# A vision block's last stretch on one core: batch 3's attention moved ahead of batch 2's routing and of most dispatch, and rows written where they stay

### What is the reference?

```python
h = einsum('bhid,oi,od->bho', x, weighted_sum, weight)
h = h + attention(layernorm(h))        # 13 nearest keys, softmax with relative bias, projection
xn2 = layernorm(h)
grouped = xn2.reshape(B, L // 32, 32, d)
logits = einsum('bgtd,des->bgtes', grouped, controller) + tie          # tie grows by row
perm = (logits == max(logits, axis=-3)).astype(x.dtype)                # one row of a group per expert
dispatched = einsum('bgtd,bgtes->bgesd', grouped, perm)
inner = relu(einsum('bgesd,desf->bgesf', dispatched, f1) + bias)
intermediate = einsum('bgesf,esfd->bgesd', inner, f2)
out = h + einsum('bgesd,bgtes->bgtd', intermediate, perm)
```

### What was edited?

Rows behind attention go straight to h and their norm straight to xn2; h2 and the two ScalarE copies per batch are gone, and a second buffer of two spread permutations takes h2's place. Behind batch 3's keys the value products of tiles 0 and 1 come ahead of the second half of the queries, and all four score tiles follow at once. Batch 2's second norm moves behind batch 3's row sums, its transpose and routing product into batch 3's output projections, and its tie, maximum and pick behind batch 3's second norm. Dispatch 0 starts behind the first attention transpose instead of behind the first probabilities, and the last `turn_perms` and batch 3's transpose move back with it.

```diff
 # TensorE, batch 2's round of the loop and behind it
-                wide(1, jw + 1)
-                for t in range(TILES):
-                    value_rows(t, j2 + 6, j3 + 6)
-                turn_xn(b, ja + 3 if b < 2 else L01 - 1, xn2_ready)
-                scores(b + 1, jw + 2, (0, 1,))
-                route(b, after(PREP, ja + 4 if b < 2 else L01), j2 + 8)
-                scores(b + 1, jw + 2, (2,))
-            scores(3, LW - 1, (3,))
+                if b < 2:
+                    ...                       # as before
+            value_rows(0, L2 - 2, L3 - 2)
+            value_rows(1, L2 - 2, L3 - 2)
+            wide(1, LW - 2)
+            value_rows(2, L2 - 2, L3 - 2)
+            value_rows(3, L2 - 2, L3 - 2)
+            scores(3, LW - 1, (0, 1, 2, 3))
 # TensorE, the last stretch
             turn_probs(3, 0, L01)
-            dispatch(0)
             turn_probs(3, 1, L01)
             last_values(0)
-            dispatch(1)
             turn_probs(3, 2, L01)
             last_values(1)
             turn_probs(3, 3, L01)
             last_values(2)
             turn_att(3, 0, L2)
+            dispatch(0)
+            last_values(3)
+            turn_att(3, 1, L2)
+            out_proj(3, 0, L2, L3)
+            turn_xn2(2, XN2_TURN)
+            turn_att(3, 2, L2)
+            out_proj(3, 1, L2, L3)
+            dispatch(1)
+            turn_att(3, 3, L2)
+            out_proj(3, 2, L2, L3)
             dispatch(2)
-            last_values(3)
-            out_proj(3, 0, L2, L3)
-            turn_att(3, 1, L2)
+            out_proj(3, 3, L2, L3)
             dispatch(3)
-            turn_perms(2, 0, PREP[0] + L01 + 2)
-            out_proj(3, 1, L2, L3)
-            turn_att(3, 2, L2)
+            route(2, after(XN2_TURN, 1), L2 + 4)
             dispatch(4)
-            out_proj(3, 2, L2, L3)
-            turn_att(3, 3, L2)
             dispatch(5)
-            out_proj(3, 3, L2, L3)
+            turn_perms(2, 0, PREP[0] + L01 + 3)
             dispatch(6)
+            turn_xn2(3, XN_TURN)
             dispatch(7)
             dispatch(8)
-            pe.wait_ge(xn2_ready, 4 * BATCH)
-            for i in range(2):
-                turn4(i, XN_TURN[i], [xn2[:, t, i * P:(i + 1) * P] for t in range(NT - TILES, NT)])
+            route(3, after(XN_TURN, 1), L2 + 5)
             dispatch(9)
-            route(3, after(XN_TURN, 1), L2 + 4)
             dispatch(10)
             dispatch(11)
 # VectorE, behind batch 3's residual
             variance(3, stat2, stat2_done, mean_var2, aggr2_done, var_eps2, eps2_added)
             spread_perm(7)
-            spread_perm(8)
             second_norm(3)
-            spread_perm(9)
-            spread_perm(10)
+            route_ties(L2 + 4)
+            route_max(2)
+            route_pick(2)
             take_xn(high_in(3))
-            spread_perm(11)
-            route_ties(L2 + 4)
+            for t in range(8, 11):
+                spread_perm(t)
+            route_ties(L2 + 5)
             route_max(3)
             route_pick(3)
+            spread_perm(11)
             for t in range(NT - TILES, NT):
                 spread_perm(t)
 # VectorE, spread_perm and residual
-                if t >= 2:
-                    dve.wait_ge(filled[dispatch_bank(t - 2, 1)], dispatch_job(t - 2) + 1)
+                if t >= 4:
+                    dve.wait_ge(filled[dispatch_bank(t - 4, 1)], dispatch_job(t - 4) + 1)
-                row = h2[:, t, :] if b is not BATCH - 1 else h[:, 4 * b + t, :]
+                row = h[:, 4 * b + t, :]
 # VectorE, ahead of batch 3's row maxima
-                if b == 2:
-                    spread_perm(0)
-                    spread_perm(1)
+            spread_perm(0)
+            spread_perm(1)
+            value_rows(2, L2 - 2, L3 - 2)
+            value_rows(3, L2 - 2, L3 - 2)
+            spread_perm(2)
+            spread_perm(3)
 # VectorE, batch 3's row maxima to its first residuals
-            row_maxima(3, 1, LW - 1)
-            route_ties(L2 - 1)
-            row_maxima(3, 2, LW - 1)
-            row_maxima(3, 3, LW - 1)
+            for t in range(TILES):
+                row_maxima(3, t, LW - 1)
             row_sums(3, 0)
-            spread_perm(2)
             row_sums(3, 1)
-            route_max(2)
-            route_pick(2)
             last_odds(0)
             row_sums(3, 2)
             last_odds(1)
+            row_sums(3, 3)
+            second_norm(2)
+            last_odds(2)
             turned(3, 0, L2)
-            spread_perm(3)
-            row_sums(3, 3)
-            last_odds(2)
+            last_odds(3)
+            residual(3, 0, L3)
             turned(3, 1, L2)
-            residual(3, 0, L3)
             spread_perm(4)
-            last_odds(3)
+            take_xn(high_in(3) - 1)
+            residual(3, 1, L3)
             turned(3, 2, L2)
 # ScalarE, each of batches 0 to 2
-                nc.scalar.copy(batch_of(xn2, b), xn[:, :, :]).then_inc(xn2_kept, 1)
-                nc.scalar.copy(batch_of(h, b), h2[:, :, :]).then_inc(h2_kept, 1)
 # GpSimd, the last stretch
-            row_parts(4)
             last_scale(0)
-            row_parts(5)
             last_scale(1)
+            row_parts(4)
             last_scale(2)
-            row_parts(6)
             last_scale(3)
-            row_parts(7)
+            row_parts(5)
+            row_parts(6)
```

More of the change, by code:

```diff
@@ L124, in build @@
         h1 = place("h1", TILES, C)
-        h2 = place("h2", TILES, C)
+        perm_more = place("perm_more", 2, 4, P, dt=F32R)
         xn = place("xn", TILES, C)
@@ L205, in build @@
         att_high_done, proj_high_done = sem("att_high_done"), sem("proj_high_done")
-        h2_kept, stat2_done, aggr2_done, eps2_added, rstd2_ready = (sem(n) for n in ("h2_kept", "stat2_done", "aggr2_done", "eps2_added", "rstd2_ready"))
-        xn2_ready, xn2_kept = sem("xn2_ready"), sem("xn2_kept")
+        stat2_done, aggr2_done, eps2_added, rstd2_ready = (sem(n) for n in ("stat2_done", "aggr2_done", "eps2_added", "rstd2_ready"))
+        xn2_ready = sem("xn2_ready")
         tied, gmax_done = sem("tied"), sem("gmax_done")
@@ L230, in build @@
         L01, L2, L3, LW = jobs_in(BATCH - 1)
[L231 to L234, removed]
+        L2 -= 1
+        PERM_TURN = L01 - 1
+        XN2_TURN = (PREP[0] + L01 + 2, PREP[1] + L01 + 2)
+        XN_TURN = (PREP[0] + L01 + 4, PREP[1] + L01 + 3)
+        END0, END1, END2, END3 = XN_TURN[0] + 1, XN_TURN[1] + 1, L2 + 6, L3 + 4
         ALONE = 6
@@ L239, in dispatch_bank, with spread @@
             return (6 if t < ALONE or t % 2 else 4) + half
+        def spread(t):
+            return (perm_bd if t % 4 < 2 else perm_more)[:, t % 2, :, :]
         def dispatch_job(t):
@@ L348, in _ @@
                                  f2_d.rearrange("(g j q a f) d -> j a q f g d", j=2, q=4, a=2, g=8)[j // 2, j % 2, q4]).then_inc(f2_loaded, 16)
-            sp.wait_ge(copied[2], L2 + 5)
-            sp.wait_ge(h2_kept, BATCH - 1)
+            sp.wait_ge(copied[2], L2 + 6)
             load_f1(f1_late, (2, 3))
@@ L406, in token_products, with turn_xn, turn_xn2 @@
                                            for k in range(8)]).then_inc(filled[i], 1)
-            def turn_xn(b, j01, ready):
-                pe.wait_ge(ready, 4 * (b + 1))
+            def turn_xn(b, j01):
+                pe.wait_ge(xn_ready, 4 * (b + 1))
                 for i in range(2):
                     turn4(i, PREP[i] + j01, [xn[:, t, i * P:(i + 1) * P] for t in range(TILES)])
+            def turn_xn2(b, jobs):
+                pe.wait_ge(xn2_ready, 4 * (b + 1))
+                for i in range(2):
+                    turn4(i, jobs[i], [xn2[:, t, i * P:(i + 1) * P] for t in range(4 * b, 4 * b + 4)])
             def wide_first(r, rows_high, jobs, jw):
@@ L486, in turn_perms @@
             def turn_perms(b, i, job):
-                pe.wait_ge(copied[2], jobs_in(b)[1] + 9)
+                pe.wait_ge(copied[2], jobs_in(b)[1] + 9 if b < 2 else L2 + 5)
                 turn4(i, job, [permT[:, t * P:(t + 1) * P] for t in range(4 * b, 4 * b + 4)])
@@ L589, in _ @@
                 values(b, 3, ja, jw)
-                turn_xn(b + 1, ja + 2, xn_ready)
+                turn_xn(b + 1, ja + 2)
                 turn_att(b, 2, j2a)
@@ L601, in _ @@
                 wide(0, jw + 1)
-                wide(1, jw + 1)
-                for t in range(TILES):
-                    value_rows(t, j2 + 6, j3 + 6)
-                turn_xn(b, ja + 3 if b < 2 else L01 - 1, xn2_ready)
-                scores(b + 1, jw + 2, (0, 1,))
-                route(b, after(PREP, ja + 4 if b < 2 else L01), j2 + 8)
-                scores(b + 1, jw + 2, (2,))
-            scores(3, LW - 1, (3,))
+                if b < 2:
+                    wide(1, jw + 1)
+                    for t in range(TILES):
+                        value_rows(t, j2 + 6, j3 + 6)
+                    turn_xn2(b, after(PREP, ja + 3))
+                    scores(b + 1, jw + 2, (0, 1,))
```

(114 more changed lines are left out.)

### Where does the old version spend its time?

The page is one execution under the profiler, slowest core; times in us unless marked ns, Lnnn a source line. Parts: engine busy times, 40 slices in busy tenths (PEclk is TensorE's granted clock), DMA queues, the critical chain, the costliest instruction groups (busy, mean ns, idle before and its releaser), DMA issues.

```text
span 265.7 us, 7637 instructions
## 1 busy us (share of the span) xinstructions
PE 242.1 (91%) x3145; PEld 206.6 (78%) x3145; DVE 181.9 (68%) x403; ACT 128.5 (48%) x243; POOL 78.3 (29%) x97
## 2 busy tenths in 40 slices
PE   2899859999999999999999999999866888989995
PEld 2899549998887899888799888878545677986662
DVE  4656713687947867966788777896897455766764
ACT  2553640445554454636435555578563433663331
POOL 8702014113520031450113387355496000000000
PEclk9999997999999999999999999999999999999999
DMA  6904975941034942005900713933999800001222
GB/s 179 356 10 129 263 147 144 214 144 65 2 79 129 195 156 81 4 19 139 159 3 2 273 47 89 191 43 70 188 194 192 305 7 5 2 2 62 83 95 82
DMA packets 35961, 30.23 MB, mean 114 GB/s; under 512 B 21288, under 2 KB 31832, under 8 KB 35928
## 3 DMA queue, kind: packets, MB, share of 16 engines
q1 hardware_dynamic: 35160, 29.72, 46.2%
q10 hardware_dynamic: 768, 0.04, 0.2%
HBM read 23.34 MB, written 4.35 MB: 104 GB/s over the span
## 4 chain that ended last, share of the span: by engine, by line
PE 72%; DVE 9%; SPq 7%; DMA 7%; issue 3%; POOL 1%; ACT 1%; ACTq 0%
PE bank L380 22%; PE bank L370 18%; PE bank L693 6%; PE bank L467 5%; PE bank L449 4%; SPq L308 4%; PE bank L725 3%; DMA bias_tab<-tab_scratch 3%; PE bank L674 3%; DMA p_bias<-L_attn_proj_b 2%; PE bank L499 2%; DVE xn L1007 2%; PE bank L619 2%; PE bank L481 2%; PE bank L504 1%
## 5 line engine op out<-in xcount | busy, mean ns | idle before, releaser
L1352 POOL TENSOR_TENSOR score<-score,row_max 128x512 f32<-128x512 f32 x16 | 16.8, 1052 | 61.7 <-DVE row_max L1036 61.7
L982 DVE TENSOR_TENSOR xT_low<-bank,xT_high 128x512 fp32r<-128x512 f32 x32 | 20.6, 686 | 14.9 <-ACT xT_high L770 14.8
L770 ACT CAST xT_high<-bank 128x512 fp32r<-128x512 f32 x32 | 17.4, 594 | 21.0 <-PE bank L370 21.0
L923 ACT COPY dispT<-bank 128x512 f32<-128x512 f32 x30 | 16.0, 598 | 7.7 <-PE bank L620 7.5
L791 ACT COPY h<-bank 128x256 f32<-128x256 f32 x16 | 6.0, 374 | 25.2 <-DVE stat L992 25.2
L370 PE MATMUL bank<-ident,x_sb 128*128 128x128 f32 x128 | 17.1, 276 | 0.1
L1025 DVE TENSOR_TENSOR v_sb<-bank,v_bias 128x256 f32<-128x256 f32 x16 | 6.4, 422 | 15.3 <-PE bank L380 8.2
L1302 DVE COPY mixed<-bank 128x512 f32<-128x512 f32 x16 | 11.1, 692 | 8.5 <-PE bank L370 8.5
L766 ACT COPY mixed<-bank 128x512 f32<-128x512 f32 x16 | 9.4, 586 | 15.4 <-PE bank L370 15.4
L693 PE MATMUL bank<-inner_bd,f_sb 64*128 64x128 f32 x256 | 15.4, 275 | 1.2 <-issue 1.2
L370 PE MATMUL bank<-ident,interT_a 128*128 128x128 f32 x64 | 15.6, 285 | 0.9 <-DVE interT_b L745 0.9
(11 more groups left out here) (155 smaller groups left out, 643.5 us busy)
## 6 DMA issues: line engine op xcount, KB each, us to landing
x_sb<-x SPq DMA_DIRECT2D x16, 512.0 KB, 5.4
f_sb<-L_ffn_f SPq DMA_DIRECT2D x16, 256.0 KB, 10.3
v_bd<-v_scratch SPq DMA_DIRECT2D x16, 136.0 KB, 4.4
k_bd<-kT SPq DMA_DIRECT2D x16, 128.0 KB, 2.6
v_scratch<-v_sb SPq DMA_DIRECT2D x8, 256.0 KB, 2.2
f_early<-L_ffn_f SPq DMA_DIRECT2D x4, 512.0 KB, 5.3
f_late<-L_ffn_f SPq DMA_DIRECT2D x4, 512.0 KB, 6.1
out<-y_sb SPq DMA_DIRECT2D x16, 128.0 KB, 1.7
```

Of the source, the lines that this page charges most:

```text
L770: nc.scalar.copy(dst, bank[i][:, :]).then_inc(high_done[i] if done is None else done, 1)
L923: nc.scalar.copy(dispT[:, half, :, 4 * t:4 * t + 4], bank[k].rearrange("p (c e) -> p e c", c=4)).then_inc(copied[k], 1)
L982: nc.vector.tensor_tensor(dst, bank[i][:, :], high_part.bitcast(F32), ALU.subtract).then_inc(copied[i], 1)
L1352: nc.gpsimd.tensor_tensor(rows, rows, row_max[:, t, :].unsqueeze(2).broadcast_to([P, 16, KEYS]), ALU.subtract).then_inc(shifted, 1)
```

### How fast was the old version?

| what | value |
|---|---|
| time, median of 3 | 265.86 us |
| the profiled execution's own time / its span | 267.47 / 265.7 us |
| PE busy | 242.1 us, 91% |
| DVE busy | 181.9 us, 68% |
| ACT busy | 128.5 us, 48% |
| POOL busy | 78.3 us, 29% |
| window 160 to 185 us: PE, DVE, ACT, POOL busy | 24.49, 20.52, 17.08, 13.22 us |
| window 192.24 to 196.87 us: PE, DVE, ACT, POOL busy | 2.39, 4.25, 2.97, 3.78 us |
| window 196.87 to 203.93 us: PE, DVE, ACT, POOL busy | 5.46, 5.97, 3.76, 5.39 us |
| window 203.93 to 210.7 us: PE, DVE, ACT, POOL busy | 4.86, 4.06, 3.57, 1.05 us |

### What was expected?

Between 160 and 210.7 us a latency chain through batch 3's attention, norm, routing and last dispatches, not a full engine, sets the end. Terms -4 + 3.4 + 1.5 + 1.5 - 0.5 = +1.9, taken as +1.3: 267.2 us, range 264.0 to 269.8.

### Faster or slower?

Change in run time: +2.8%.

The kernel after takes 273.89 us (272.98 to 274.69, 4 runs) against 265.74 us for the one before (264.9 to 267.26, 4 runs): a ratio of 1.0277, 95% interval 1.022 to 1.0334. It is slower by 8.15 us of the medians. The two profiled executions differ by 7.2 us of span (272.9 and 265.7 us).

A forecast was written before the change was run, and what follows sets the result against it.

The forecast's parts named there:

- Attention 4 us shorter: Batch 3's attention part, 168.87 to 192.24 us before: its last residual was to come about 4 us earlier in all.
- The first part of the term: Batch 3's attention: row maxima about 1.3 us earlier, as batch 2's norm, low parts, tie, maximum and pick leave its front.
- fewer dispatches between tiles: Batch 3's attention: fewer dispatches between its tiles, with the earlier row maxima, bring the last residual about 4 us earlier.
- Norm to pick 4.9 us longer (3.4 + 1.5): Second norm's end to batch 3's pick: low parts some 3.4 us later, dispatch 8 with its spread 1.5 us more.
- the second term: Between batch 3's low parts and pick: dispatch 8 with its spread ahead of the routing product, 1.5 us more.
- Pick to expert products 1.0 us longer (1.5 - 0.5): Behind batch 3's pick: spread 11 and dispatch 11 before the last permutation transpose cost about 1.5 us; spread buffers return 0.5.
- The 0.5 us to be had from four spread buffers: At the end of the routing part: four spread buffers were to give back 0.5 us.
- Some of it may overlap.: Whole latency chain: some of the +1.9 us sum may overlap, so +1.3 us was taken.
- Straight writes give nothing: ScalarE copies removed in batches 0 to 2 lie off the latency chain, as TensorE is full there; given nothing.
- The other side: attention 7 us shorter, and a faster norm: Attention shrinks 7 us, its tiles not waiting on VectorE, norm under 2.50 us: about 263 us; faster by over 1%, 0.12.

### Why was the prediction wrong?

The main cause of the measured slowdown is the order of the tail behind batch 3's second norm. Batch 2's tie, maximum and pick, its permutation transpose and dispatches stand in front of batch 3's own transpose and routing, and one spread with its dispatch stands in front of the last permutation transpose. From the norm's end to batch 3's pick the kernel before took 7.05 us and the one after 12.92; from there to the first expert product 6.78 and 8.10. Three orders of this tail were put back and everything else of the change was kept: batch 3's transpose and high parts ahead of batch 2's permutation transpose and a dispatch, batch 3's routing product ahead of two dispatches, and the spread of tile 11 ahead of batch 3's tie. The stretch from batch 2's last residual to the end then took 105.82 us, against 105.79 before and 112.19 after, and the whole kernel 1.004 times the one before (0.9987 to 1.0094). Of the 6.37 us won back 3.96 lie between norm and pick and 1.30 between pick and first expert product; 1.06 lie behind it, where nothing was put back, and are not shown to be the order's.

The prediction had this mechanism, but it summed its terms to +1.9 us, took +1.3, and forecast 267.2 us with a range to 269.8; measured were 273.89 us. It weighed a win of 4 us in batch 3's attention against a loss of 5.9 us behind it. The win was half as large (2.05 us), and the loss larger (7.19 us, and 1.26 us more behind the first expert product). Step by step:

1. *Attention 4 us shorter.* This is the term that failed most: the stretch from batch 2's last row statistic to the end of batch 3's second norm shrank by only 2.05 us (36.96 to 34.91). The first part of the term held: the row maxima began 1.3 us earlier relative to that statistic (7.59 us behind it instead of 8.88). The way of V through memory was not costed. V's last rows left VectorE 6.5 us behind the statistic instead of 7.0, but the last load of V's windows was issued 11.8 us behind it instead of 11.2, and the second value product waited for it. With the store and the loads of V left out for batch 3, the stretch was 1.29 us shorter. The other part, fewer dispatches between tiles, won almost nothing at the end: from the fourth value product to the last row statistic 10.15 us before and 10.05 after. Two dispatches instead of three stand there, but also batch 2's transpose, and its low parts, 1.28 us on VectorE between the first two residuals. What of the missing 0.7 us each of these cost was not isolated.
2. *Norm to pick 4.9 us longer (3.4 + 1.5).* Measured 5.87. The places were right: with batch 3's transpose and high parts moved ahead of batch 2's permutation transpose and a dispatch, the low parts began 1.98 us behind the norm's end instead of 5.85, and this stretch fell by 3.34 us. The sizes were short: the low parts came 3.99 us later behind the norm instead of 3.4, and from them to the pick it was 1.88 us longer instead of 1.5. A part of the first is the granted clock of TensorE: it did nothing from 195 to 197.5 us, the clock was granted at 0.70 and 0.62 in the two windows of 2.5 us behind that, and eight transposes took 1.91 us; with matmuls of no use in the gap they took 1.06, and the low parts came 0.96 us earlier. What made the second term 0.4 us too small was not isolated. The prediction took the durations of full clock for work that stands behind a new wait. The page "TensorE: Matmul & The Clock Gate" of the Trainium skill (Part 1: The HAM clock gate) says that a gate halves the array's clock from 2.4 to 1.2 GHz when it has been idle; the trace agrees here, as the lower share follows the gap of 2.99 us.
3. *Pick to expert products 1.0 us longer (1.5 - 0.5).* Measured +1.32. With the spread of tile 11 ahead of the tie the stretch took 6.79 us, as before. The 0.5 us to be had from four spread buffers appeared in part: from the last permutation transpose to the first expert product it was 6.39 us instead of 6.73, and the waits of 0.76 and 0.23 us that the spreads had before are gone. But also with the spread early that transpose began 0.38 us behind the pick, where before it was 0.05, as three dispatches instead of two stand between the routing product and it.
4. *"Some of it may overlap."* The sum was cut from +1.9 to +1.3 without a row for it. The measured stages show no such overlap: the three terms came to +5.14 us (-2.05 + 5.87 + 1.32), all of them links of one chain.
5. *Straight writes give nothing.* Right: alone on the kernel before they gave 0.9953 (0.9891 to 1.0014), with the stages unchanged.
6. *The other side: attention 7 us shorter, and a faster norm.* Neither. Attention won 2.05 us, and the norm of batch 3 took 2.50 us again, beside GpSimd's row parts, where batch 2's took 1.29 us while GpSimd was idle but for its end. The page "SBUF — State Buffer" (SBUF: two separate sides) of the Trainium skill says that VectorE and GpSimd share one port pair under an exclusive lock, which an instruction of VectorE takes in a 2-port mode or with two inputs in SBUF. The two durations agree with it, but no run here moved the row parts away, so the cause of the 2.50 us is argued and not shown.

Two readings of the prediction were slightly off and changed nothing: the tie of batch 3 began at 201.77 us and not 201.75, and 0.7 + 0.9 us are 1.6 and not 1.5.

Beside these, the part behind the first expert product was 1.26 us longer (56.26 against 55.00 us), which nobody forecast. All of it lies in its first 16 us, up to the long run of 188 products (16.03 against 14.75 us); from there to the end the two kernels agree within 0.02 us. In those 16 us TensorE had gaps in which it waited for nothing that the profile shows: 1.14 and 1.23 us before, 1.65, 0.18, 0.17 and 1.27 us after. The first of them was 1.33 to 1.65 us in the six other kernels, and 1.55 us in the one with the orders of before, so it grows without the new order, too; what sets it stays open. The stages account for 6.40 us and the part ahead of them for 0.8, together the 7.2 us between the two profiled executions. The rest up to 8.15 us is the choice of executions: the one profiled before took 267.47 us, 1.73 above its median, the one after 274.69, 0.80 above. The granted clock differs between executions of one kernel, too: it was 0.981 to 0.987 over the whole span in all four of the kernel after, while the one before took 264.15 to 266.71 us in the executions in which it was 1.00. So a part of the 8.15 us may belong to the executions and not to the change.

### What carries over to other kernels?

Here moving one chain to the front paid only as far as its suppliers moved too: V's loads took back 1.29 us of the win. Ask for each step which transfer feeds it. What is pushed back lands in the queue of every in-order engine, and the order that counts there is that of the chain that ends last: here batch 3's transpose and high parts had to stand ahead of batch 2's permutation transpose on TensorE and ScalarE, while VectorE's order could stay. Add the links of one serial chain in full, and price what follows a new wait of TensorE also by rows at the lower clock.

### What did the runs show of the hardware that was not expected?

Filling TensorE's gap did not buy a steady clock: in that run the share was 1.00 from 195 to 200 us but 0.75 from 205 to 210 us, behind a wait of only 1.87 us, and 0.84 and 0.82 from 170 to 180 us, where the waits ahead of the transposes were 0.82 and 0.66 us. These waits alone do not decide it: the kernel after has the same two and was granted 1.00 from 165 to 180 us.

The low share moves between executions, also early in the span. Between 38 and 46 us five of the eight traces have windows of 2 us at 0.50 to 0.58 and three have 1.00 throughout. From the fourth to the fifth row statistic, around this stretch, it was 26.57 us in the profile of the kernel after and 23.90 us in that of the kernel with batch 3's transpose first; everything behind it moved with it. Times of single executions are then hard to compare by their ends, while stages counted from a common point agree within some 0.05 us where clock and code are the same.

The windows of this filler run:

```profile
170.00:175.00 5.00, 3.16 (x45) 2.26 (x41) 4.58 (x9) 2.85 (x5) 3.33 (x4) 0.84 0.91 135
175.00:180.00 5.00, 5.00 (x81) 3.89 (x78) 3.25 (x9) 3.38 (x7) 1.25 (x2) 0.82 0.01 4
...
195.00:200.00 5.00, 4.72 (x27) 3.64 (x26) 2.40 (x4) 1.94 (x5) 2.15 (x5) 1.00 1.15 189
...
205.00:210.00 5.00, 4.03 (x13) 2.93 (x12) 3.23 (x4) 2.15 (x4) 2.29 (x4) 0.75 0.09 14
```
